# A post-norm decoder block on one core: one branch, wider score calls, heads rotated from PSUM, and new orders and banks

## The chip, the cores and the metric

The kernel runs on 1 core of one Trainium2 chip. The metric is device time in microseconds. The engines are TensorE (PE; its weight loads are PEld), VectorE (DVE), ScalarE (ACT), GpSimd (POOL) and SyncE (SP), which here only issues DMAs. Each executes its own instructions in program order and waits on semaphores for the others. TensorE writes to PSUM, eight banks of 128 x 512 float32.

## What is computed

Sixteen sequences of 128 tokens with 256 channels go through three sublayers, each followed by a residual and a layer normalisation:

```python
q = rope(rms_norm(x @ Wq.T + bq)) * q_gain      # 16 heads of 16
k = rope(rms_norm(x @ Wk.T + bk))               # 4 heads, each shared by 4 query heads
a = causal_softmax(q @ k.T / 4) @ v             # v = x @ Wv.T + bv
x1 = layernorm(x + a @ Wo.T + bo)
# mixer: the keys are x1, the values ctx; w = -exp(time_decay), u = time_first
y_t = (sum_{i<t} exp((t-1-i)w + k_i) ctx_i + exp(u + k_t) ctx_t) / (the same sums without ctx)
x2 = layernorm(x1 + y)
h = relu((x2 @ sign(up).T) * up_scale)          # 1024 wide
out = layernorm(x2 + (h @ sign(down).T) * down_scale * output_scale)
```

## The kernel before

The sequences go in eight pairs p = 0 to 7; a tile is 128 partitions by the pair's data (T = 2 sequences). For every engine the program holds a list, written out by hand, of steps of the pairs; several pairs are in flight at a time, and the lists fix the order. Waits are semaphore counts: `done` waits for a step of the pair, `freed` for a buffer's last reader one or two pairs back, `landed` for a DMA.

The steps of a pair, with the engine and the line of their main instruction:

- `project` (PE, L275 in float32, L281 for the bias): q, k and v of both sequences into two banks. `take_heads` (ACT, L889) copies q and k to `qk` in SBUF, `take_values` (L898) takes v, `squares` (L906) squares `qk`.
- `head_sums` (DVE, L1441), `first_guess` (ACT, L913, L916), `newton_rms` (DVE, L1446 to L1454): the RMS scale. `rope_cosines` (L1463), `rope_sines` (L1475, two halves), `rope_sum` (L1483), all DVE on `qk`. `scale_heads` (POOL, L1280) multiplies by the scale.
- `high_heads` (ACT, L922), `low_heads` (DVE, L1490), `swap_keys` (L1497): float16 high and low parts in `stack`. SP's `head_rows` transposes it by DMA into `rows` (L233).
- `scores` (PE): four calls a pair, m = 0 to 3, each for two of the eight groups of a pair's 16 heads. A group is four heads in one bank, made by 32-row matmuls of 512 columns, two for each group (L314), and then the causal mask is added by 64-row matmuls of 256 columns (L321). `exps` (ACT, L929) takes two banks, 1024 columns.
- `products` (PE, L341), `take_products` (ACT, L936), `attention_to_tokens` (PE, L351), `attend_norm` (DVE, L1504, L1508), `attention_to_channels` (PE, L360), `take_channels` (ACT, L943), `project_out` (PE, L367, L371), `residual` (DVE, L1517).
- Layer normalisation n = 0, 1, 2: `moments` (DVE, L1524, L1532), `inverse_root` (POOL, L1219, L1222), `normed` (DVE, L1544).
- Mixer: `x1_to_channels` (PE, L380), `keys` (ACT, L954), `keys_by_context` (POOL, L1259), `scan` (DVE, L1552), `mix` (DVE, L1562), `log_den` and `first_rec` (ACT, L961, L968), `den_by_rec` (POOL, L1266), `num_by_rec` (DVE, L1610), `refine` (DVE, L1572), `add_mixed` (DVE, L1579; the sum in channels), `mixed_to_tokens` (PE, L389).
- Feed-forward: `x2_to_channels` (PE, L397), `high_x2` (ACT, L974), `low_x2` (DVE, L1586); in four chunks n `ffn_up` (PE, L411), `relu` (ACT, L982), `high_bits` (ACT, L989), `low_bits` (DVE, L1594, for chunks 0, 1 and 3; POOL, L1272, for chunk 2), `ffn_down` (PE, L424); then `scale_out` (DVE, L1600), `add_out` (POOL, L1287), normalisation 2 and SP's `store`.

A flag that tells whether the gains are large chooses between two forms of the scores. TensorE's list is cut at each pair's scores, and every piece stands twice, under `pe.If` and `pe.Else`, eight times in all; here the plain form runs. VectorE has eight `dve.If` around a few instructions, which are passed over here. Loads of later pairs are issued from ScalarE's queue.

The banks are fixed for most steps:

```python
PJ, AC, WO, X1, ZT, X2, DN = 2, 5, 0, 4, 2, 5, 0
PV = (1, 5)
UP = (5, 5, 3, 3)
SC = (6, 0, 6, 6)
```

Of the kernel before, what the change touches and what calls it, by code (L numbers as in the profile page):

```python
# [16 lines left out]
H, KVH = 16, 4  # L17
HD = D // H
KVD = KVH * HD
NQK = H + KVH  # L20
DFF = 1024
# [6 lines left out]
VW = 32  # L28
BR = 97
HALF = S // 2  # L30
# [10 lines left out]


def active(p):

    return 0 <= p < PAIRS


def build(nc, x, xT, ctxT, wqkv, biases, gains, wo, decay_in, first_in, up, down, up_s, down_s, out_s,
          rope_cos, rope_sin, ident_in, out):
    with ExitStack() as ctx:  # L50
# [7 lines left out]

        wqkv_sb = sb("wqkv_sb", [128, NC, E])
        wo_sb = sb("wo_sb", [128, NC, D])  # L60
        bias_in = sb("bias_in", [BR, E + D])
        bias_rows = sb("bias_rows", [BR, E + D], BF16)
        bias_rest = sb("bias_rest", [BR, E + D])
        ones_b = sb("ones_b", [BR, 128], BF16)
        gain_in = sb("gain_in", [128, T, H])
# [9 lines left out]
        guard = sb("guard", [128, 1], I32)  # L75
        masked_f = sb("masked_f", [128, 2, REP, HALF])
        masked = sb("masked", [128, REP, HALF], BF16)
        later_f = sb("later_f", [128, 2, 2, S])
        later = sb("later", [128, 2, S], BF16)
        up_f = sb("up_f", [128, NC, DFF])  # L80
        up_sb = sb("up_sb", [128, NC, DFF], F16)
        dn_f = sb("dn_f", [128, NJ, D])
# [15 lines left out]
        xT_sb = sb("xT_sb", [128, 2, NC, T, S])  # L98
        x_sb = sb("x_sb", [128, 2, T, D])
        ctxT_sb = sb("ctxT_sb", [128, 2, NC, T, S])  # L100
        qk = sb("qk", [128, 2, T * NQK, HD])
        v_sb = sb("v_sb", [128, 2, T, KVH, VW])
        sq = sb("sq", [128, T * NQK, HD])
# [6 lines left out]
        msq = sb("msq", [128, T * NQK])  # L110
        vy3 = sb("vy3", [128, T * NQK])
        rscale = sb("rscale", [128, T * NQK])
        rope_a = sb("rope_a", [128, T * NQK, HD])
        rope_b = sb("rope_b", [128, T * NQK, HD])
        rot = sb("rot", [128, T * NQK, HD])
        qn = sb("qn", [128, T * NQK, HD])
        stack = sb("stack", [128, 2, BLOCKS, KVH, 2, HD], F16)
        rows = sb("rows", [128, 2, BLOCKS, 128], F16)
        maskq_f = sb("maskq_f", [128, REP, S])
# [3 lines left out]
        probs = sb("probs", [128, T * KVH, REP, 128])  # L123
        prec = sb("prec", [128, T, H])
        att_un = sb("att_un", [128, T, REP, S])
        att = sb("att", [128, T, H, HD])
        attT_sb = sb("attT_sb", [128, NC, T, 128])
        r1 = sb("r1", [128, T, D])
        x1 = sb("x1", [128, T, D])
        stats = [sb(f"stats{n}", [128, T, 6]) for n in range(3)]  # L130
# [52 lines left out]
        setup_dve = sem("setup_dve")  # L183
        setup_act = sem("setup_act")
        up_ready = sem("up_ready")
        dn_ready = sem("dn_ready")

        def done(eng, name, p, k=None):

# [1708 lines left out]
```

## Time and profile before

| | us |
|---|---|
| median of 3 runs | 252.61 |
| lowest and highest | 248.38, 254.39 |
| the profiled execution | 246.79 |
| its span, first to last instruction | 244.9 |
| busy: PE, DVE, ACT, POOL | 192.2, 184.3, 135.3, 88.4 |
| mean granted TensorE clock | 0.895 of 2.4 GHz |

An engine's busy time counts its recorded instructions, overlaps once. TensorE's records have modelled ends and overlap, so its busy time isn't its work at full rate; the start of one matmul to the start of the next is the better measure. "Idle before" is the engine's idle time ahead of an instruction, with what ended it; "issue" means that no engine or DMA shown released it.

### The profile page before, as it was taken

How to read it: one execution, taken by the hardware profiler on the slowest of the kernel's cores; microseconds unless marked ns; L12 is line 12 of the kernel's file. 1: busy time of each engine (PE TensorE's matmuls, PEld its weight loads, DVE VectorE, ACT ScalarE, POOL GpSimd, SP SyncE). 2: the span in 40 equal slices, each digit the busy share in tenths (PEclk: the TensorE clock that was granted, in tenths of full speed). 3: DMA queues.
4: the chain of work that ended last, by engine and by line, in shares of the span. 5: the costliest groups of instructions: out<-in, count | busy, mean ns of one | idle time of the engine just before them, and what ended most of it. 6: DMA issues, size and time to landing. Idle time of an engine off the chain costs nothing. (4 is left out here: it accounts for less than half of the span.)

```text
span 244.9 us, 3879 instructions
## 1 busy us (share of the span) xinstructions
PE 192.2 (78%) x1240; PEld 112.2 (46%) x1240; DVE 184.3 (75%) x399; ACT 135.3 (55%) x250; POOL 88.4 (36%) x109
## 2 busy tenths in 40 slices
PE   2675989959849995998979968995999776296960
PEld 1232134433423540664726534583377564174840
DVE  1788396847694496399994996899859998999542
ACT  1534668745626192758658646873667663346630
POOL 8330220130342033234341434266235554347152
PEclk9979659996895697799979999999799999979996
DMA  6697040151310070102400420024031001001111
GB/s 199 211 375 118 0 102 12 37 117 22 88 47 3 0 150 5 47 0 87 68 3 0 116 70 18 1 88 111 3 88 43 0 4 43 0 3 43 43 43 43
DMA packets 19207, 15.00 MB, mean 61 GB/s; under 512 B 14307, under 2 KB 14563, under 8 KB 18918
## 3 DMA queue, kind: packets, MB, share of 16 engines
q1 hardware_dynamic: 15856, 9.71, 14.2%
q10 hardware_dynamic: 3318, 4.83, 6.9%
q8 instruction: 24, 0.39, 0.7%
q14 instruction: 9, 0.07, 0.1%
HBM read 9.29 MB, written 2.10 MB: 46 GB/s over the span
## 5 line engine op out<-in xcount | busy, mean ns | idle before, releaser
L929 ACT ACTIVATE probs<-banks 128x1024 f32<-128x1024 f32 x32 | 32.4, 1021 | 21.6 <-PE banks L321 21.2
L314 PE MATMUL banks<-rows 32*128 32x512 f16 x128 | 23.2, 445 | 19.0 <-issue 15.9
L982 ACT ACTIVATE hid<-banks,ups_man 128x256 f32<-128x256 f32 x64 | 26.9, 473 | 20.1 <-PE banks L411 19.9
L275 PE MATMUL banks<-wqkv_sb,xT_sb 128*128 128x384 f32 x64 | 29.5, 617 | 7.9 <-DMA wqkv_sb<-wqkv_dram 4.5
L411 PE MATMUL banks<-x2hi,up_sb 128*128 128x256 f16 x128 | 31.7, 285 | 5.2 <-DVE x2lo L1586 3.2
L424 PE MATMUL banks<-dn_sb,hid_hi 128*128 128x256 bf16 x128 | 30.8, 281 | 5.6 <-DVE hid_lo L1594 4.5
L411 PE MATMUL banks<-x2lo,up_sb 128*128 128x256 f16 x128 | 31.6, 284 | 0.0
L424 PE MATMUL banks<-dn_sb,hid_lo 128*128 128x256 bf16 x128 | 30.6, 279 | 0.0
L1280 POOL TENSOR_TENSOR qn<-rot,rscale 128x640 f32<-128x640 f32 x8 | 11.2, 1404 | 43.3 <-DVE rscale L1454 40.1
L1266 POOL TENSOR_TENSOR newt<-ratio,rec 128x512 f32<-128x512 f32 x8 | 11.3, 1417 | 35.4 <-ACT rec L968 35.4
L275 PEld LDWEIGHTS banks<-wqkv_sb,xT_sb 128*128 128x128 f32 x64 | 14.8, 243 | 19.1 <-issue 11.2
L1552 DVE TENSOR_TENSOR_SCAN state<-dec_sb,ke 128x1032 f32<-128x1032 f32 x8 | 19.4, 2427 | 4.3 <-POOL ke L1259 4.1
L341 PE MATMUL banks<-probs,v_sb 128*32 128x512 f32 x128 | 20.5, 718 | 1.8 <-ACT probs L929 1.8
L989 ACT ACTIVATE hid_hi<-hid 128x512 f16<-128x512 f32 x32 | 19.9, 632 | 0.5 <-DVE r L1517 0.3
L1222 POOL TENSOR_TENSOR rstd<-veps,half_neg 128x2 f32<-128x2 f32 x24 | 19.1, 796 | 2.0
L1594 DVE TENSOR_TENSOR hid_lo<-hid,hid_hi 128x512 f16<-128x512 f32 x24 | 17.7, 744 | 2.8 <-ACT hid_hi L989 2.8
L424 PEld LDWEIGHTS banks<-dn_sb,hid_hi 128*128 128x128 f16 x128 | 12.8, 100 | 12.4 <-issue 5.1
L314 PEld LDWEIGHTS banks<-rows 32*128 32x128 f16 x128 | 4.0, 95 | 31.0 <-issue 23.2
L411 PEld LDWEIGHTS banks<-x2hi,up_sb 128*128 128x128 f16 x128 | 13.0, 101 | 10.9 <-DVE x2lo L1586 4.0
L1272 POOL TENSOR_TENSOR hid_lo<-hid,hid_hi 128x512 f16<-128x512 f32 x8 | 10.4, 1296 | 21.0 <-ACT hid_hi L989 21.0
L1287 POOL TENSOR_TENSOR r<-o,x 128x512 f32<-128x512 f32 x8 | 11.0, 1379 | 18.0 <-DVE o L1600 15.2
L1219 POOL TENSOR_SCALAR veps<-mv 128x2 f32<-128x2 f32 x24 | 8.7, 361 | 21.3 <-DVE mv L1532 20.3
(107 smaller groups left out, 388.0 us busy)
## 6 DMA issues: line engine op xcount, KB each, us to landing
out_dram<-outb SPq DMA_DIRECT2D x8, 256.0 KB, 2.0
xT_sb<-xT_dram ACTq DMA_DIRECT2D x6, 256.0 KB, 2.8
x_sb<-x_dram ACTq DMA_DIRECT2D x6, 256.0 KB, 2.7
ctxT_sb<-ctxT_dram ACTq DMA_DIRECT2D x6, 256.0 KB, 3.0
up_f<-up_dram SPq DMA_DIRECT2D x1, 1024.0 KB, 9.0
dn_f<-down_dram SPq DMA_DIRECT2D x1, 1024.0 KB, 10.7
xT_sb<-xT_dram SPq DMA_DIRECT2D x2, 256.0 KB, 3.3
x_sb<-x_dram SPq DMA_DIRECT2D x2, 256.0 KB, 7.0
```

The source lines that it names most:

```text
L275: nc.tensor.matmul(banks[:, PJ + t, 0:E], xT_sb[:, p % 2, c, t, :], wqkv_sb[:, c, :], start=(c == 0), stop=False)
L314: nc.tensor.matmul(banks[:, SC[m] + s], q[r:r + VW, kb, :], q[r:r + VW, HB * t:HB * t + REP, :].rearrange("p j s -> p (j s)"), start=(k == ...
L341: nc.tensor.matmul(banks[r:r + VW, PV[t], :], v_sb[:, p % 2, t, g, :], probs[:, KVH * t + g].rearrange("p j s -> p (j s)"), start=True, st ...
L411: mm = nc.tensor.matmul(banks[:, UP[n], s * T * S:(s + 1) * T * S], up_sb[:, c, j * 128:(j + 1) * 128], part[:, c, :, :].rearrange("p t s ...
L424: mm = nc.tensor.matmul(banks[:, DN, t * D:(t + 1) * D], part[:, j, t * S:(t + 1) * S], dn_sb[:, j, :], start=(j == 0 and t == 0 and m == ...
L929: nc.scalar.activation(probs[:, KVH * (m // 2) + m % 2:KVH * (m // 2) + m % 2 + 3:2].rearrange("p n j s -> p n (j s)"), banks[:, SC[m]:SC[ ...
L982: nc.scalar.activation(hid[:, j, :], banks[:, UP[n], (j % 2) * T * S:(j % 2 + 1) * T * S], ACT.Relu, scale=ups_man[:, j:j + 1]).then_inc(s ...
L989: nc.scalar.activation(hid_hi[:, 2 * n:2 * n + 2], hid[:, 2 * n:2 * n + 2], ACT.Copy)\
L1222: nc.gpsimd.tensor_tensor(rstd[n][:], veps[n][:], half_neg[:], ALU.pow)\
L1266: nc.gpsimd.tensor_tensor(newt[:], ratio[:, :, 1], rec0[:], ALU.mult).then_inc(sems["newt_done"], 1)
L1552: nc.vector.tensor_tensor_scan(state[:, 1:2 * W + 1], dec_sb[:].rearrange("p c a t s -> p (c a t s)"), ke[:].rearrange("p c a t s -> p (c ...
L1594: nc.vector.tensor_tensor(hid_lo[:, 2 * n:2 * n + 2], hid[:, 2 * n:2 * n + 2], hid_hi[:, 2 * n:2 * n + 2], ALU.subtract).then_inc(sems[f"l ...
```

## The change

- **One branch.** TensorE reads the flag once, ahead of project(2), and the rest of its list stands once under `pe.If` and once under `pe.Else`. VectorE's eight `dve.If` stay.
- **Four score groups per call.** `scores(p, t)` takes the four groups of one sequence into four banks, with the mask as 32-row matmuls of 128 columns; `exps(p, t, h)` still takes two banks.
- **Rope from PSUM.** `take_heads` and `qk` are gone: `squares`, `rope_cosines` and `rope_sines` read the projection's banks.
- **Mixer result turned to tokens.** `ny` is transposed, and `add_mixed` subtracts it from x1 in tokens, into `z` in SBUF; `moments` and `normed` of n = 1 read `z` and not PSUM.
- **Engines.** The table `ON` gives for each pair the engine (G for GpSimd, V for VectorE) of `scale_heads`, `keys_by_context`, the four `low_bits` and `add_out`. Of the 32 `low_bits` 25 go to GpSimd (8 before). `dec_sb` is made by GpSimd.
- **Orders, banks and buffers.** All lists are written anew, with a bank for each step and pair, and more copies of many buffers. `freed` is gone; explicit `done` lines in the lists stand for it. SP issues all loads. The constants' order at the start is changed, and up and down weights are staged in `hid`.

```diff
+        XT_N = 3
+        X_N = 3
+        CTX_N = 2
+        V_N = 3
...
+        PROBS_N = 3
...
+        R1_N = 2
+        X1_N = 2
+        MV_N = 2
+        KE_N = 2
+        Z_N = 2
+        X2_N = 3
+        HID_N = 2
+        R3_N = 2
+        OUT_N = 2
...
-        PJ, AC, WO, X1, ZT, X2, DN = 2, 5, 0, 4, 2, 5, 0
-        PV = (1, 5)
-        UP = (5, 5, 3, 3)
-        SC = (6, 0, 6, 6)
+        ON = dict(
+            qn_done="GGVVGGGG",
+            kv_done="VGGGGGGV",
+            lo0_done="GGGGGGVV",
+            lo1_done="GGGGGGVG",
+            lo2_done="GGGGGGVV",
+            lo3_done="GGGGGGVV",
+            r3_done="VGGVVVGV")
+        PJ = (0, 2, 4, 4, 6, 6, 6, 4)
+        SC = (((4, 2), (0, 6)), ((0, 2), (4, 2)), ((0, 4), (6, 0)), ((6, 4), (2, 4)),
+              ((6, 2), (4, 0)), ((6, 2), (6, 2)), ((4, 2), (6, 4)), ((0, 6), (2, 0)))
...
@@ SP @@
+            head_rows(0)
+            head_rows(1)
+            done(sp, "qkv_mm", 3)
+            load_xT(6)
+            head_rows(2)
+            done(sp, "r1_done", 0)
+            load_x(3)
+            done(sp, "scores_mm", 1)
+            head_rows(3)
+            done(sp, "qkv_mm", 4)
+            load_xT(7)
+            done(sp, "kv_done", 0)
+            load_ctx(2)
+            head_rows(4)
...
@@ TensorE @@
+            def scores(p, t, guarded):
+                b = (SC[p][t][0], SC[p][t][0] + 1, SC[p][t][1], SC[p][t][1] + 1)
...
+                for k, kb in enumerate((HB * t + REP, T * HB + t)):
+                    for g in range(KVH):
+                        r = VW * g
+                        nc.tensor.matmul(banks[:, b[g]], q[r:r + VW, kb, :],
+                                         q[r:r + VW, HB * t:HB * t + REP, :].rearrange("p j s -> p (j s)"),
+                                         start=(k == 0), stop=False)
...
+                for h in range(S // QTR):
+                    for g in range(KVH):
+                        r = VW * g
+                        mm[g] = nc.tensor.matmul(banks[:, b[g]].rearrange("p (j s) -> p j s", j=REP)
+                                                 [:, :, h * QTR:(h + 1) * QTR], later[r:r + VW, h, :], masked[r:r + VW],
+                                                 start=False, stop=(h == S // QTR - 1 and not guarded))
...
             project(0)
-            pe.wait_ge(sems["qk_out"], 1)
-            pe.wait_ge(sems["v_out"], 1)
             project(1)
...
+            def from_scores(guarded):
+                project(2)
+                done(pe, "sin_done", 2)
...
+                scores(0, 0, guarded)
+                scores(0, 1, guarded)
+                done(pe, "probs_done", 0, 1)
+                project(3)
...
+                scores(6, 1, guarded)
+                attention_to_channels(5)
+                products(6, 0)
+                project_out(5)
+                done(pe, "probs_done", 6)
+                ffn_up(0, 0)
+                ffn_up(0, 1)
...
+            with pe.If(plain):
+                from_scores(False)
+            with pe.Else():
+                from_scores(True)
-            with pe.If(guard_flag[0]):
-                from_scores_0(True)
-            with pe.Else():
-                from_scores_0(False)
...
@@ ScalarE @@
+            masks()
+            decay_rates()
+            squares(0)
+            now_gains()
+            take_values(0)
+            mean_log(0)
+            first_root(0)
+            squares(1)
+            take_values(1)
+            take_values(2)
+            high_heads(0)
...
+            done(act, "dn_mm", 1, 2)
+            high_bits(2, 1)
...
@@ VectorE @@
             split_biases()
             gains_constants()
+            small_constants()
             head_sums(0)
+            done(dve, "v_out", 0)
+            rope_cosines(0)
             rope_sines(0)
...
+                q = banks[:, PJ[p]:PJ[p] + T, 0:QK].rearrange("p t (h d) -> p t h d", d=HD)
+                nc.vector.tensor_tensor(rot[:, p % ROPE_N].rearrange("p (t h) d -> p t h d", t=T), q,
+                                        cos_sb[:].unsqueeze(1).unsqueeze(1).to_broadcast([128, T, NQK, HD]), ALU.mult)\
+                    .then_inc(sems["cos_done"], 1)
...
+                nc.vector.tensor_tensor(z[:, p % Z_N].rearrange("p t d -> p (t d)"), x1[:, p % X1_N].rearrange("p t d -> p (t d)"),
+                                        banks[:, YT[p]], ALU.subtract).then_inc(sems["z_done"], 1)
```

## Rows read from the trace of the kernel before

**Rows 1.** Busy time (and instructions) by stretch, then clock, DMA share, GB/s.
```profile
0.00:24.00 24.00, 13.55 (x30) 6.62 (x30) 15.59 (x39) 8.69 (x20) 9.46 (x22) 0.93 0.75 230
24.00:110.00 86.00, 73.25 (x399) 34.10 (x400) 58.15 (x128) 48.99 (x79) 19.59 (x21) 0.80 0.19 45
110.00:220.00 110.00, 90.61 (x691) 60.16 (x690) 96.39 (x198) 66.93 (x129) 48.59 (x53) 0.95 0.15 41
220.00:244.90 24.90, 14.74 (x124) 11.30 (x121) 14.21 (x36) 10.72 (x23) 10.73 (x13) 0.92 0.11 43
sum 244.90, PE 192.15 PEld 112.17 DVE 184.34 ACT 135.33 POOL 88.37; mean PE 48.04 PEld 28.04 DVE 46.09 ACT 33.83 POOL 22.09
```

**Rows 2.** Waits of TensorE: total us, times, longest.
```profile
PE banks L314 <- issue: 15.9, 7, 3.0
```

**Rows 3.** Timeline of TensorE, the scores after one branch: start, us, what, [idle before].
```profile
55.22 0.60 PE L314 MATMUL banks<-rows 32*128 32x512 f16 x4 [3.00 <-issue]
```

**Rows 4.** Timeline of VectorE, just after.
```profile
56.77 0.26 DVE L1504 RECIPROCAL prec<-banks 128x16 f32<-128x16 f32 x1 [3.88 <-PE banks L351]
```

**Rows 5.** Timeline of TensorE: a scores call, the next step, and a products call.
```profile
101.83 0.60 PE L314 MATMUL banks<-rows 32*128 32x512 f16 x4
102.37 0.39 PE L321 MATMUL banks<-masked,later 64*128 64x256 bf16 x4
102.69 0.28 PE L411 MATMUL banks<-x2hi,up_sb 128*128 128x256 f16 x1
...
118.43 1.07 PE L341 MATMUL banks<-probs,v_sb 128*32 128x512 f32 x8
```

**Rows 6.** Groups by line: operation, shapes, count; busy us, mean ns; idle before.
```profile
L1594 DVE TENSOR_TENSOR hid_lo<-hid,hid_hi 128x512 f16<-128x512 f32 x24 | 17.7, 744 | 2.8 <-ACT hid_hi L989 2.8
L1272 POOL TENSOR_TENSOR hid_lo<-hid,hid_hi 128x512 f16<-128x512 f32 x8 | 10.4, 1296 | 21.0 <-ACT hid_hi L989 21.0
L1610 DVE TENSOR_TENSOR guess<-ratio,rec 128x512 f32<-128x512 f32 x8 | 6.7, 840 | 0.0
L1483 DVE TENSOR_TENSOR rot<-rope_a,rope_b 128x640 f32<-128x640 f32 x8 | 6.5, 817 | 0.0
L889 ACT ACTIVATE qk<-banks 128x640 f32<-128x640 f32 x8 | 5.6, 702 | 16.5 <-PE banks L281 16.5
L1412 DVE TENSOR_SCALAR dec_sb<-dec_sb,tdec 128x516 f32<-128x516 f32 x2 | 1.9, 992 | 0.0
```

**Rows 7.** One line's instructions: duration ns min/median/max, first and last start us.
```profile
L1475 DVE TENSOR_TENSOR rope_b<-qk,sin_sb x16: 479/485/1566, 12.8 to 135.1; 128x320 f32<-128x320 f32 x16
```

**Rows 8.** Timeline of VectorE and GpSimd at 87 us.
```profile
86.96 1.97 DVE L1475 TENSOR_TENSOR rope_b<-qk,sin_sb 128x320 f32<-128x320 f32 x2
...
87.12 1.45 POOL L1266 TENSOR_TENSOR newt<-ratio,rec 128x512 f32<-128x512 f32 x1 [9.20 <-ACT rec L968]
```

**Rows 9.** Timeline at the start: TensorE's project(1) and first scores, ScalarE's high_heads(0).
```profile
12.20 4.51 PE L275 MATMUL banks<-wqkv_sb,xT_sb 128*128 128x384 f32 x8 [1.77 <-issue]
...
17.70 0.74 ACT L922 ACTIVATE stack<-qn 128x640 f16<-128x640 f32 x1
...
24.33 0.60 PE L314 MATMUL banks<-rows 32*128 32x512 f16 x4 [2.49 <-DMA rows<-stack]
```

**Rows 10.** DMA issues: KB each, median us to landing.
```profile
osc_b<-out_s_dram SPq DMA_DIRECT2D x1, 0.5 KB, 6.7
```

**Rows 11.** The chain that ended last: start us, us, what.
```profile
225.53 1.91 PE banks L424 x16
227.44 0.89 PE banks L411 x8
...
228.72 0.47 ACT hid L982
...
234.92 0.64 ACT hid_hi L989
...
236.33 1.06 PE banks L424 x8
```

More of the change, by code:

```diff
@@ L217, in build @@
+        MASKS = 8
+        GUARDS = 3
         block = ctx.enter_context(nc.Block())
@@ L1663, in _ @@
+            keys_by_context(0)
+            newton_rms(4)
+            with dve.If(guarded):
+                row_maxima(3)
+            scan(0)
+            done(dve, "attT_tr", 1)
+            attend_norm(2, 0)
+            mix(0)
+            low_heads(4)
+            swap_keys(4)
+            head_sums(5)
             num_by_rec(0)
+            done(dve, "v_out", 5)
+            rope_cosines(5)
             residual(1)
-            moments(0, 1, r1)
-            refine(0)
-            head_sums(4)
@@ new lines, in _ @@
+            attend_norm(3, 0)
+            rope_sum(5)
+            done(dve, "rscale_done", 5)
+            head_sums(6)
+            done(dve, "v_out", 6)
+            rope_cosines(6)
+            rope_sines(6)
+            residual(2)
+            with dve.If(guarded):
+                row_maxima(4)
+            attend_norm(3, 1)
+            low_heads(5)
+            moments(0, 2)
+            add_mixed(0)
+            newton_rms(6)
+            moments(1, 0)
+            swap_keys(5)
+            normed(0, 2)
@@ new lines, in _ @@
+            newton_rms(7)
+            done(dve, "z_done", 1)
+            normed(0, 3)
+            low_x2(0)
+            mix(2)
+            low_heads(7)
+            done(dve, "x1_done", 3)
+            residual(5)
+            swap_keys(7)
+            moments(0, 5)
+            num_by_rec(2)
+            moments(1, 1)
+            attend_norm(6, 0)
+            refine(2)
+            with dve.If(guarded):
+                row_maxima(7)
+            attend_norm(6, 1)
+            scan(3)
+            normed(1, 1)
@@ new lines, in _ @@
+            done(dve, "ny_done", 2)
+            mix(3)
+            add_mixed(2)
+            low_x2(1)
+            moments(1, 2)
+            num_by_rec(3)
+            normed(0, 4)
+            refine(3)
+            normed(1, 2)
+            scale_out(0)
+            add_mixed(3)
+            add_out(0)
+            done(dve, "z_done", 3)
+            normed(0, 5)
+            moments(1, 3)
+            moments(2, 0)
+            scan(4)
+            residual(6)
+            normed(1, 3)
+            moments(0, 6)
@@ new lines, in _ @@
+            num_by_rec(5)
+            normed(2, 0)
+            refine(5)
+            scan(6)
+            normed(1, 4)
+            add_mixed(5)
+            mix(6)
+            moments(1, 5)
+            done(dve, "out_done", 0)
+            scale_out(2)
+            normed(0, 7)
+            num_by_rec(6)
+            low_x2(4)
+            done(dve, "r3_done", 2)
+            normed(1, 5)
+            keys_by_context(7)
+            moments(2, 2)
+            refine(6)
+            scan(7)
@@ new lines, in _ @@
+            add_mixed(6)
+            low_x2(5)
+            mix(7)
+            moments(1, 6)
+            normed(2, 1)
+            landed(dve, "stored", 0)
+            normed(2, 2)
+            done(dve, "out_done", 1)
+            scale_out(3)
+            num_by_rec(7)
+            add_out(3)
+            refine(7)
+            done(dve, "r3_done", 3)
+            normed(1, 6)
+            moments(2, 3)
+            add_mixed(7)
+            low_x2(6)
+            moments(1, 7)
+            done(dve, "out_done", 2)
```

1904 lines of the change are left out of this document (870 added, 1034 removed).

## The prediction

> **What bounds the kernel now.** I read the busy times by stretch first [rows 1]: the start up to the first scores, an early half (24 to 110 us), a late half (110 to 220), and the end. Over the span of 244.9 us TensorE is busy 192.15, VectorE 184.34, GpSimd 88.37. None is full, so the question is which one is short where. VectorE is busy 15.6, 58.2, 96.4 and 14.2 us in the four stretches, so it is idle 8.4, 27.9, 13.6 and 10.7 us, 60.6 in all. In the late half it is busy 88% of the time: that half is VectorE's. The early half isn't: VectorE is busy 68%, TensorE is recorded busy 85% at a granted clock of 0.80, between its levels of 1.2 and 2.4 GHz (the late half has 0.95). There TensorE and the waits on it set the pace.
>
> The waits say which. The longest wait of TensorE itself is 15.9 us ahead of L314, the scores, in seven pieces, and no engine released it ("issue") [rows 2]. L314 is what follows each `pe.If`. The timeline shows one: TensorE stops for 3.00 us and starts scores(2, 0) at 55.22 [rows 3]; VectorE then stands for 3.88 us until 56.77, for a transposition queued behind those scores [rows 4]. Two more such stalls in the early half are of this size, so it holds some 8.8 us of the 15.9.
>
> **The change part by part.** I count VectorE's work, then its idle time in each stretch; the sum is the span.
>
> *VectorE's work.* Before, it does 24 of the 32 `low_bits`, after it 7: 17 fewer at 744 ns [rows 6] is -12.6. It takes over `scale_heads` twice, priced like the sum of the same 640 columns, 817 ns [rows 6]: +1.6; `keys_by_context` twice and `add_out` five times, each two operands of 512 columns as in L1610, 840 ns [rows 6]: +5.9. The two multiplications that made `dec_sb`, 1.9 us [rows 6], go to GpSimd. Rotations read PSUM instead of the copy in SBUF; no row shows that form, and other operations with one PSUM operand stand near the same price per column, so I count nothing and bound it by 10% of some 2.8 us a pair, 2 us either way. Mixer, moments and normalisations keep their counts. Sum: 184.3 [rows 1] - 12.6 + 1.6 + 5.9 - 1.9 = 177.3 us.
>
> *The start.* Two things are put in front of the first heads. `small_constants` and `decay_rates` now stand before them on VectorE and ScalarE and wait for the parameters; the last of these took 6.7 us to land [rows 10] and is issued behind one more load, so I expect it near 12 us: about 1 us late. And ScalarE has `take_values(2)` ahead of `high_heads(0)`. It needs project(2), behind project(1) and the one branch. project(1) took 4.51 us at the slow clock before [rows 9]; now it can follow project(0) at once (about 10.4 to 14.9), then up to 3 us of branch [rows 3], then 3 to 4.5 us of project(2): ScalarE reaches `high_heads(0)` near 21.7 instead of 17.70 [rows 9]. Behind it wait `low_heads`, `swap_keys` and SP's transposition of the rows; the first scores move from 24.33 [rows 9] to about 28.5, and VectorE's idle time here from 8.4 to 12.6. If project(2) runs at full clock and the branch is hidden, it is 2 us less; if the parameters come late, 3 more.
>
> *Branches.* Eight become one, and that one is counted in the start above. In the early half 8.8 us of stalls go with their 3.88-like waits on VectorE. In the late half 7.1 us go, but VectorE has other work there; I credit a third.
>
> *Score groups.* A call of two groups takes 0.54 us for four matmuls of 512 columns and 0.32 for four masks (101.83, 102.37, 102.69) [rows 5]: 0.86, four times a pair, 27.5 us in all. A call of four groups has eight matmuls and sixteen masks of 128 columns, twice a pair. Lower bound: all four row groups run together, as the four column groups of L341 do (eight records of 512 columns in 1.07 us from 118.43 [rows 5]); then 0.86 a call, 13.8 in all. Upper bound: still two at a time, 2 x 0.54 + 16 x 0.08 = 2.36 a call, 37.8 in all. I take the matmuls as fully together and the masks at 0.50, since sixteen weight loads are many: 1.04 a call, 16.6, so TensorE wins 10.9, half of it in the early stretch: 5.4. The upper bound costs 10.3 instead.
>
> *Heads from PSUM.* The copy `qk`, eight times 702 ns on ScalarE [rows 6], goes; for the four pairs of the early half it shortens the path to the rows by 2.8 us. Its price is that the bank stays taken until VectorE's rotations are through; the rotating banks cover that, and without them project would wait some 2 us a pair.
>
> *Buffers, banks and orders.* Three copies of xT, x and v, two of r1, x1, ke, hid and r3, and banks chosen by pair take away waits for a buffer. They also let attention of later pairs run ahead: the first feed-forward matmul stands behind scores(6, 1). I give this 3 us of the early idle and 2 of the late.
>
> *Mixer turned, moved loads.* `ny` is transposed instead of the sum, and z is subtracted from x1 in tokens: same counts, nothing. All loads now stand in SP's queue between the transpositions; `head_rows(3)` to (7) wait behind loads, whose own waits (r1, kv, projections of earlier pairs) are over by then. Cover: pairs run ahead by two; without it each row transposition moves by the wait in front of it.
>
> *Idle time after.* Start 12.6. Early: 27.9 - 8.8 - 5.4 - 2.8 - 3 = 7.9. Late: 13.6 - 2.4 - 2 = 9.2. End: 10.7, less about 1.7 as pair 7's `add_out` goes to VectorE: 9.0. Sum 38.7, and 177.3 + 38.7 = 216.0 us of span. The profiled execution took 246.79 us with a span of 244.9, so 1.9 lie around it: 217.9. The three timed runs have a median of 252.61, 2.4% above the profiled one; at that ratio it would be 223. I put down 220.
>
> *GpSimd and the shared path.* Its `low_bits` rise from 8 to 25, 17 x 1.296 = 22.0 us more, against nine instructions it gives up (some 11.7 at the same price): 88.4 [rows 1] becomes about 99 of 216 us. It isn't full, but it holds VectorE: two rotations of 485 ns median (maximum 1566 [rows 7]) took 1.97 us from 86.96, where GpSimd's multiplication began at 87.12 [rows 8]. So a meeting costs VectorE about 1.0 us. GpSimd has net eight more wide instructions; meetings so far are a few of each kind, so I expect 2 us more, within the rounding from 217.9 to 220. The Trainium skill (page "SBUF — State Buffer", section "SBUF: two separate sides") speaks against this part: the shared port pair is an exclusive lock, and the one that comes second is blocked for the other's whole instruction. The trace agrees with 1.97 us; if all 17 additional `low_bits` blocked VectorE for their length, the sum would be 22 us higher, near 240.
>
> **The rivals.**
>
> 1. *Fuller engines.* With two more pairs in flight VectorE's middle idle time falls to 5 us: 177.3 + 12.6 + 5 + 9 + 1.9 = 206. For: the late half was 88% busy already. Against: in-order queues never ran that full over a long stretch here.
> 2. *Score groups stay two at a time, and the start is later.* TensorE loses 10.3 instead of winning 10.9; with half of that early and 3 us later start: 218 + 11 + 3 = 232. For: the four matmuls of L314 that a call has now overlap by two [rows 5]. Against: those of L341 overlap by four.
> 3. *GpSimd's held port.* Each additional `low_bits` finds VectorE in an operation with two operands: 218 + 22 = 240, and with the wait of each TensorE chunk for 1.3 instead of 0.74 us, 17 x 0.55 = 9 more: 249, no change. For: [rows 7, 8]. Against: the 24 `low_bits` on VectorE average 744 ns, near an undisturbed one.
> 4. *The late feed-forward becomes a chain (slower).* The eight feed-forwards start when about half of VectorE's work is done, near 112 us. There is one hid_hi and one hid_lo, so `high_bits` waits for ffn_down of the pair before. If the four chunks of a pair didn't overlap, each would take 0.87 up, two casts with ReLU of 0.47, 0.64 for the high bits [rows 11], 1.3 for the low ones [rows 6] and 0.87 down, some 4.6 us, 18 a pair: 112 + 8 x 18 + 7 = 263. It decides from 16.5 us a pair (251). Against: at the end of the kernel before, the down projection of pair 6 and both projections of pair 7, interleaved, 96 matmuls, went through from 225.53 to 237.39, 12 us, with the same single hid_hi and hid_lo [rows 11].
>
> **How the numbers follow.** Forecast (210 to 230) 0.52; fuller engines (198 to 210) 0.18; rival 2 (230 to 241) 0.14; held port (242 to 257) 0.09; chain (above 257) 0.07. A measurement of this kernel tells about 2%, 5 us, from no change; the three runs shown lie 2.4% apart. Faster: 0.52 + 0.18 + 0.14 = 0.84; same 0.09; slower 0.07. The range 202 to 245 leaves out the chain, most of the held port and the lower third of rival 1, about 0.2.
>
> **What would show it.** Right: no "issue" wait of 2 to 3 us ahead of scores after the first; first scores between 26 and 31 us; a scores call of four groups near 1.0 us; VectorE's work near 177 and over 85% busy between 40 and 200; GpSimd near 99. Wrong: scores calls above 1.5 us; TensorE waiting for hid_lo from GpSimd for more than 10 us in all; VectorE's work above 185, which is the held port; feed-forwards more than 14 us apart. If VectorE's idle time in the middle stays above 30 us without branches, the branches were cover for other waits, and the forecast fails from there.

## The result, and the profile after

The changed kernel takes 213.2 us (median of 10 runs, 211.6 to 214.9) beside 250.1 us (10 runs) of the kernel before on the same chip: ratio 0.862, 95% interval 0.857 to 0.866. It is faster by 36.9 us. The profiled execution has a span of 213.3 us. Some executions, among them the profiled ones of this kernel and of three runs below (one branch alone, eight branches, copied heads), take over 1.5% longer than the fastest of the same kernel; the ratios are formed without such executions, the medians with them.

Busy time by stretch (the stretch, its length, PE, PEld, DVE, ACT and POOL busy with instructions, granted clock, DMA share, GB/s), which answers to [rows 1]:

```profile
0.00:24.00 24.00, 11.05 (x30) 5.89 (x30) 15.68 (x45) 11.65 (x25) 8.58 (x21) 0.89 0.71 249
24.00:110.00 86.00, 73.83 (x717) 42.63 (x718) 77.64 (x180) 60.96 (x103) 22.72 (x28) 0.95 0.35 71
110.00:190.00 80.00, 60.82 (x490) 48.28 (x490) 75.67 (x125) 46.15 (x94) 62.72 (x56) 0.91 0.05 17
190.00:213.30 23.30, 15.00 (x135) 12.74 (x132) 18.97 (x44) 11.20 (x25) 8.45 (x12) 0.92 0.16 59
sum 213.30, PE 160.69 PEld 109.55 DVE 187.96 ACT 129.96 POOL 102.47; mean PE 40.17 PEld 27.39 DVE 46.99 ACT 32.49 POOL 25.62
```

The early stretch has changed its character: in the same 86 us TensorE has 717 recorded matmuls instead of 399 (a pair's scores are 48 of them instead of 32, so a part of this is the smaller masks), at a granted clock of 0.95 instead of 0.80, and VectorE is busy 77.6 us instead of 58.2. VectorE's idle time is 8.3, 8.4, 4.3 and 4.3 us, 25.3 in all where it was 60.6. Its work has not fallen: 188.0 us after 184.3.

TensorE's waits (total us, times, longest), which answer to [rows 2]:

```profile
PE banks L415 <- DMA rows<-stack: 12.0, 2, 10.7
PE banks L502 <- DVE x L1514: 6.9, 3, 4.2
PE banks L534 <- POOL hid_lo L1247: 6.7, 5, 2.9
PE banks L415 <- issue: 1.5, 1, 1.5
```

Seven stalls of 15.9 us ahead of the scores are one of 1.5, and that one stands behind no branch: TensorE's list waits there for VectorE's `residual`, which ends at 63.66 us, and the scores start at 63.76. What TensorE waits for now is the first rows and, late, VectorE's x and GpSimd's low bits.

TensorE's timeline at the start and at one scores call (start, us, line, tile, count, [idle before]), which answers to [rows 5, 9]:

```profile
9.36 2.74 PE L376 MATMUL banks<-wqkv_sb,xT_sb 128*128 128x384 f32 x8
...
13.17 1.23 PE L376 MATMUL banks<-wqkv_sb,xT_sb 128*128 128x384 f32 x3 [0.74 <-issue]
...
26.99 1.04 PE L415 MATMUL banks<-rows 32*128 32x512 f16 x8 [10.66 <-DMA rows<-stack]
...
36.43 0.61 PE L415 MATMUL banks<-rows 32*128 32x512 f16 x8
36.87 0.39 PE L422 MATMUL banks<-masked,later 32*128 32x128 bf16 x16
37.19 0.66 PE L453 MATMUL banks<-id_f,att_un 128*128 128x128 f32 x4
```

project(1), from 9.36, takes 2.74 us at a granted clock of 1.00; before it took 4.51 at 0.62. ScalarE's `high_heads(0)` comes 2.0 us later than in [rows 9]:

```profile
19.70 0.74 ACT L873 ACTIVATE stack<-qn 128x640 f16<-128x640 f32 x1 [2.99 <-POOL qn L1228]
```

Four score groups take 0.76 us from 36.43 to 37.19, less than two groups took before (0.86), and less than the lower bound of the prediction.

Groups by line (count; busy us, mean ns; idle before), which answer to [rows 6, 7], and for one line the shortest, median and longest instruction in ns:

```profile
L1514 DVE TENSOR_SCALAR x<-z,mv,rstd 128x256 f32<-128x256 f32 x16 | 13.4, 877 | 1.4 <-POOL rstd L1221 0.8 <-POOL r L1253 0.6
L1446 DVE TENSOR_TENSOR rope_b<-banks,sin_sb 128x320 f32<-128x320 f32 x16 | 7.0, 480 | 0.0
L1247 POOL TENSOR_TENSOR hid_lo<-hid,hid_hi 128x512 f16<-128x512 f32 x25 | 33.9, 1376 | 3.8 <-ACT hid_hi L933 3.8
```
```profile
L1514 DVE TENSOR_SCALAR x<-z,mv,rstd x16: 403/1203/1353, 81.4 to 192.8; 128x256 f32<-128x256 f32 x16
```

The same line of the kernel before, where x came from PSUM:

```profile
L1544 DVE TENSOR_SCALAR x<-banks,mv,rstd 128x256 f32<-128x256 f32 x16 | 8.0, 540 | 2.4 <-POOL rstd L1222 2.3
```
```profile
L1544 DVE TENSOR_SCALAR x<-banks,mv,rstd x16: 535/540/545, 73.8 to 223.9; 128x256 f32<-128x256 f32 x16
```

From SBUF the second normalising takes 403 ns at its shortest, and the median is three times that; from PSUM all 16 took 535 to 545 ns. Most of these instructions stand in the stretch in which GpSimd is busy 78% of the time.

### The profile page after: what moved, and what is told of

Its sections match the earlier page's. It is cut to its first block, busy times and chain, and to the rows that moved or that the text cites. A ratio compares the mean times of both kernels' runs of the same rounds, so it can differ in the third digit from the quotient of the medians.

```text
span 213.3 us, 3915 instructions
## 1 busy us (share of the span) xinstructions
PE 160.7 (75%) x1368; PEld 109.5 (51%) x1368; DVE 188.0 (88%) x390; ACT 130.0 (61%) x246; POOL 102.5 (48%) x115
## 4 chain that ended last, share of the span: by engine, by line
PE 37%; DVE 25%; POOL 11%; issue 9%; ACT 8%; DMA 6%; SPq 2%; POOLq 0%; DVEq 0%; ACTq 0%
PE banks L376 7%; PE banks L443 6%; PE banks L475 5%; PE banks L534 5%; POOL hid_lo L1247 4%; DVE x L1514 4%; PE banks L518 4%; DMA osc_b<-out_s_dram 4%; DVE ratio L1535 3%; PE banks L415 3%; POOL rstd L1221 3%; ACT probs L880 3%; ACT hid L927 2%; DMA rows<-stack 2%; DVE hid_lo L1578 2%
## 5 line engine op out<-in xcount | busy, mean ns | idle before, releaser
L1247 POOL TENSOR_TENSOR hid_lo<-hid,hid_hi 128x512 f16<-128x512 f32 x25 | 33.9, 1376 | 3.8 <-ACT hid_hi L933 3.8
L927 ACT ACTIVATE hid<-banks,ups_man 128x256 f32<-128x256 f32 x64 | 26.4, 476 | 13.4 <-PE banks L518 13.3
L518 PE MATMUL banks<-x2hi,up_sb 128*128 128x256 f16 x128 | 29.6, 276 | 2.9 <-DVE x2lo L1571 2.9
L376 PE MATMUL banks<-wqkv_sb,xT_sb 128*128 128x384 f32 x64 | 25.6, 548 | 5.5 <-DMA wqkv_sb<-wqkv_dram 4.5
L518 PE MATMUL banks<-x2lo,up_sb 128*128 128x256 f16 x128 | 29.5, 276 | 0.0
L415 PE MATMUL banks<-rows 32*128 32x512 f16 x128 | 10.7, 409 | 14.7 <-DMA rows<-stack 12.0
L443 PE MATMUL banks<-probs,v_sb 128*32 128x512 f32 x128 | 16.8, 604 | 1.4 <-ACT probs L880 1.2
L518 PEld LDWEIGHTS banks<-x2hi,up_sb 128*128 128x128 f16 x128 | 12.7, 99 | 6.4 <-DVE z L1565 1.9
L1228 POOL TENSOR_TENSOR qn<-rot,rscale 128x640 f32<-128x640 f32 x6 | 7.8, 1294 | 17.1 <-DVE rscale L1421 11.8
L1535 DVE SCALAR_TENSOR_TENSOR ratio<-ke,now_gain,state 128x512 f32<-128x512 f32 x16 | 15.6, 1013 | 0.0
L475 PE MATMUL banks<-wo_sb,attT_sb 128*128 128x256 f32 x64 | 15.1, 379 | 0.0
L1514 DVE TENSOR_SCALAR x<-z,mv,rstd 128x256 f32<-128x256 f32 x16 | 13.4, 877 | 1.4 <-POOL rstd L1221 0.8
```

Of the source, the lines that this page charges most:

```text
L376: nc.tensor.matmul(banks[:, b + t, 0:E], xT_sb[:, p % XT_N, c, t, :], wqkv_sb[:, c, :], start=(c == 0), stop=False)
L443: nc.tensor.matmul(banks[r:r + VW, PV[p][t], :], v_sb[:, p % V_N, t, g, :], probs[:, (T * p + t) % PROBS_N, g].rearrange("p j s -> p (j s) ...
L475: mm = nc.tensor.matmul(banks[:, WO[p], t * D:(t + 1) * D], attT_sb[:, c, t, :], wo_sb[:, c, :], start=False, stop=(t == T - 1 and c == NC ...
L518: mm = nc.tensor.matmul(banks[:, UP[p][n], s * T * S:(s + 1) * T * S], up_sb[:, c, j * 128:(j + 1) * 128], part[:, c, :, :].rearrange("p t ...
L927: nc.scalar.activation(hid[:, p % HID_N, j, :], banks[:, UP[p][n], (j % 2) * T * S:(j % 2 + 1) * T * S], ACT.Relu, scale=ups_man[:, j:j + ...
L1247: nc.gpsimd.tensor_tensor(hid_lo[:, 2 * n:2 * n + 2], hid[:, p % HID_N, 2 * n:2 * n + 2], hid_hi[:, 2 * n:2 * n + 2], ALU.subtract).then_i ...
```

## The experiments

Each run has runs of the kernel before beside it on its chip (medians 247.5 to 251.1 us). Parts of the change were done alone or undone, and then VectorE was given less work in several ways. What was expected of a run stands in the quoted block ahead of its result.

**One branch alone, in the kernel before.** The eight steps stand behind one `pe.If`; order, banks and engines are those of before.

```diff
+            def every_pair(guarded):
+                for step in (from_scores_0, from_scores_1, from_scores_2, from_scores_3, from_scores_4, from_scores_5,
+                             from_scores_6, from_scores_7):
+                    step(guarded)
+
             with pe.If(guard_flag[0]):
-                from_scores_0(True)
+                every_pair(True)
             with pe.Else():
-                from_scores_0(False)
-            with pe.If(guard_flag[0]):
...
+                every_pair(False)
```

> The kernel before with its eight pe.If joined into one, nothing else. Theory (stalls of 15.9 us in all go, and in the early half nearly all of that reaches the end, in the late half a third): the issue wait ahead of L314 falls from 15.9 to under 4 us and the time by 9 to 13 us, ratio 0.95 to 0.965. Rival (the stalls were cover: whoever waits behind them would have waited for something else): the issue wait goes as well, but the time falls by under 4 us, ratio above 0.985.

Measured: 222.6 us (219.5 to 224.1), ratio 0.895 [0.884, 0.907], 25 us faster. Both theories had it far too small. Its early stretch:

```profile
24.00:110.00 86.00, 76.78 (x528) 39.52 (x528) 73.02 (x169) 61.19 (x105) 28.18 (x29) 0.96 0.26 55
```

The clock is 0.96 with nothing else changed, and a project matmul of this stretch averages 494 ns instead of 601. (Over whole executions it is 0.94 to 0.96 in the four of this kernel and 0.88 to 0.90 in the seven of before.) On the timelines the first scores of pairs 1 to 7 come 2.2, 5.2, 8.4, 13.4, 18.1, 21.9 and 25.3 us earlier than before: 3.6 us for each branch on average (2.2 to 5.0), in the late half as in the early one. What stands behind a stall can be read too. From scores(2, 0) to the start of `project_out` the steps are the same before and with one branch:

```profile
55.22 0.60 PE L314 MATMUL banks<-rows 32*128 32x512 f16 x4 [3.00 <-issue]
...
62.87 2.29 PE L371 MATMUL banks<-wo_sb,attT_sb 128*128 128x256 f32 x8
```
```profile
49.98 0.60 PE L314 MATMUL banks<-rows 32*128 32x512 f16 x4
...
55.29 1.89 PE L371 MATMUL banks<-wo_sb,attT_sb 128*128 128x256 f32 x8
```

They take 7.65 us behind the stall and 5.31 without it; before, the granted clock was 0.68 from 55.20 to 59.70 us and 0.63 from there to 65.00. So this stall cost TensorE 3.00 us of wait and 2.3 us of slower matmuls; a part of such losses is made up later, as the average of 3.6 us shows.

**Eight branches, in the kernel after.** The list is cut at the scores of each pair, with an Else each; nothing else is touched.

```diff
             with pe.If(plain):
-                from_scores(False)
+                from_scores_0(False)
             with pe.Else():
-                from_scores(True)
+                from_scores_0(True)
+            with pe.If(plain):
+                from_scores_1(False)
...
```

> The changed kernel with its list cut at each pair's scores into eight pe.If, nothing else. Theory (VectorE is 88% busy and has work of other pairs, so it covers most of a stall of 2 to 3 us on TensorE): seven new issue waits, some 14 us on TensorE, but only 4 to 8 us on the time, ratio to before 0.875 to 0.895. Rival (the one branch is the main gain): 13 us or more, ratio above 0.91.

Measured: 237.4 us (236.1 to 239.9), ratio 0.961 [0.954, 0.969]: 24 us of the 36.9 are gone, seven branches at 3.5 each on average. TensorE's waits, and the early stretch of this run:

```profile
PE banks L415 <- issue: 16.6, 8, 3.6
...
PE banks L422 <- issue: 3.1, 1, 3.1
PE banks L376 <- issue: 2.7, 1, 2.7
```
```profile
24.00:110.00 86.00, 64.52 (x518) 34.40 (x518) 59.89 (x137) 46.12 (x75) 14.65 (x18) 0.84 0.30 62
```

The "issue" waits and the low clock (0.84) are back, and VectorE stands again (59.9 us busy). The rival, that the one branch is the main gain, holds from both sides.

**Eight branches without the other form.**

```diff
             with pe.If(plain):
                 from_scores_0(False)
-            with pe.Else():
-                from_scores_0(True)
             with pe.If(plain):
                 from_scores_1(False)
...
```

> As e2 (eight pe.If in the changed kernel), but the pe.Else with the guarded form is left out, so that each branch passes over no code; for large gains this kernel would do nothing on TensorE. Theory (the price is the loading of code behind a jump over a long body): the issue waits ahead of L415 go, and the time is within 2 us of the changed kernel, ratio to before 0.855 to 0.87, with about 13 code loads (q8) and not 25. Rival (the branch itself stops the engine: the comparison and the emptied queues): as e2, ratio 0.94 to 0.97.

Measured: 213.4 us (213.1 to 213.9), ratio 0.868 [0.858, 0.878], that of the changed kernel. So a branch as such costs nothing here. The queue that loads the engines' code (packets, MB, share of the DMA engines' time), in the order before, eight branches in the kernel after, eight without the other form, after:

```profile
q8 instruction: 24, 0.39, 0.7%
```
```profile
q8 instruction: 25, 0.41, 0.7%
```
```profile
q8 instruction: 11, 0.18, 0.4%
```
```profile
q8 instruction: 13, 0.21, 0.4%
```

With one branch in the kernel before it is 11 packets too. In the trace of before each of the six stalls of 1.7 us or more ahead of the scores begins within 1.2 us of such a load (the loads begin at 52.34, 71.04, 91.93, 121.48, 144.22 and 168.18 us and take 1.0 to 1.4 us). So skipping a body costs loads, and TensorE stands while they come. The Trainium skill (page "Runtime: NRT & Kernel Launch", section "Instruction fetch mechanics") says that a taken branch to a target outside the pages at hand forces a fetch before execution goes on; these counts and the 16.6 us of "issue" agree.

**Score groups one after the other.** The order of the loops is swapped, so that all matmuls of one row group follow each other.

```diff
-                for k, kb in enumerate((HB * t + REP, T * HB + t)):
-                    for g in range(KVH):
+                for g in range(KVH):
+                    for k, kb in enumerate((HB * t + REP, T * HB + t)):
```

> The changed kernel with the loops of a scores call turned round: each group's two matmuls and four masks follow each other on the same rows, so four groups no longer run at a time. If the matmuls lose their overlap a call goes from 0.76 us to some 8 x 0.21 + 16 x 0.05 = 2.5 us, 28 us more of TensorE's time in sixteen calls. Theory (VectorE sets the time, TensorE has slack): under 10 us more, ratio to before below 0.90. Rival (TensorE sets the early half, so four groups are worth what they save there): 15 us or more, ratio above 0.92.

Measured: 214.2 us (213.7 to 214.8), ratio 0.869 [0.862, 0.875], at most 1 us more than after (213.2, and 213.8 in its second set of runs). But a call is hardly longer:

```profile
35.43 0.62 PE L415 MATMUL banks<-rows 32*128 32x512 f16 x8
35.88 0.43 PE L422 MATMUL banks<-masked,later 32*128 32x128 bf16 x16
36.23 0.66 PE L453 MATMUL banks<-id_f,att_un 128*128 128x128 f32 x4
```

0.80 us where after has 0.76, and not the 2.5 that the expectation works from: in this order the groups keep their overlap. So the run shows that the order within a call doesn't matter, and not what four groups in a call are worth; that stays unmeasured.

**Heads copied to SBUF again.** ScalarE copies the projection to `qk` as before; squares and rotations read that.

```diff
+                nc.scalar.activation(qk[:, p % 2].rearrange("p (t h) d -> p t (h d)", t=T), banks[:, PJ[p]:PJ[p] + T, 0:QK],
+                                     ACT.Copy).then_inc(sems["qk_out"], 1)
...
-                q = banks[:, PJ[p]:PJ[p] + T, 0:QK].rearrange("p t (h d) -> p t h d", d=HD)
...
+                nc.vector.tensor_tensor(rot[:, p % ROPE_N], qk[:, p % 2],
+                                        cos_sb[:].unsqueeze(1).to_broadcast([128, T * NQK, HD]), ALU.mult)\
```

> The changed kernel with the copy of q and k to SBUF on ScalarE put back: squares and rotations read the copy, TensorE's bank is free once the copy and v are out. Theory (ScalarE has room, the copy adds 0.7 us to the path of each pair's heads): 1 to 3 us more, ratio 0.865 to 0.875. Rival (banks held through the rotations cost what the copy costs): within 1 us, ratio 0.857 to 0.866.

Measured: 221.8 us (218.9 to 222.7), ratio 0.895 [0.877, 0.914]: 8.6 us more than after by the medians, some 7 by the ratios (0.868 for the eight branches without the other form, on the same chip), and more than either side expected. Rotations by the sines in this run:

```profile
L1452 DVE TENSOR_TENSOR rope_b<-qk,sin_sb x16: 474/483/1566, 15.9 to 99.2; 128x320 f32<-128x320 f32 x16
```

Their mean is 740 ns; from PSUM it is 480, and none of the 16 takes more than 481. The same two rotations, after and in this run, each begun half a us behind the same multiplication of GpSimd (qn, from 18.39 and 18.44 us, of 1.28 and 1.72 us):

```profile
18.89 0.88 DVE L1446 TENSOR_TENSOR rope_b<-banks,sin_sb 128x320 f32<-128x320 f32 x2
```
```profile
18.95 1.97 DVE L1452 TENSOR_TENSOR rope_b<-qk,sin_sb 128x320 f32<-128x320 f32 x2
```

So reading PSUM not only saves the copy: it takes the rotations out of GpSimd's way. That is not the whole price. The first scores come up to 1.6 us later than after until 65 us and 5.7 us later from 84 us on. In between TensorE waits 2.14 us ahead of one scores call and 1.66 us for VectorE's att, which stands behind two rotations of 2.87 us; behind these waits the granted clock falls to 0.62 and 0.64, and a `project` takes 4.54 us where after has 2.85, a `project_out` 2.90 where after has 1.89. This is read from one execution.

**Constants behind the first heads.** `small_constants`, `decay_rates`, `now_gains` and `decays` stand some steps later on their engines.

```diff
-            decay_rates()
             squares(0)
-            now_gains()
...
             high_heads(0)
...
+            decay_rates()
+            now_gains()
```

> The changed kernel with small_constants, decay_rates, now_gains and decays moved behind the first heads, as the kernel before had them. Theory (the wait for osc_b, 3.1 us on VectorE and 3.6 on ScalarE, delays the first rows and with them all): first scores at about 23.5 us and not 27, the time falls by 2.5 to 3.5 us, ratio 0.845 to 0.855. Rival (VectorE's list makes up for it, as the start has other work): under 1 us.

Measured: 213.0 us (212.5 to 214.5), ratio 0.868 [0.856, 0.880]. The first scores come at 25.42 us and not at 23.5. In the kernel after they came at 26.99, but with the start unchanged they also came at 26.45 (after again) and 25.52 (the first run with a multiply on ScalarE, below). So the move brings the first scores 0 to 1.6 us, and the time doesn't change.

**Low bits back on VectorE.** 19 of GpSimd's 25 go to VectorE, which then has 26.

```diff
-            lo0_done="GGGGGGVV",
-            lo1_done="GGGGGGVG",
+            lo0_done="VVVVVVVV",
+            lo1_done="VVVVVVVV",
...
-            lo3_done="GGGGGGVV",
+            lo3_done="VVVVVVVV",
```

> The changed kernel with 19 of GpSimd's 25 low_bits on VectorE (26 of 32, before had 24), put into its list where GpSimd began them in the trace. Theory (each low_bits on GpSimd holds VectorE's two-operand work for part of its length): VectorE's work rises by 19 x 0.68 = 13 us for the new instructions and falls by some 8 us for what is no longer held, the time rises by 3 to 8 us, ratio 0.875 to 0.895. Rival (plain count of VectorE's work, no holding): 12 us or more, ratio above 0.91. Second rival (holding costs all that the move saves): within 2 us, ratio 0.855 to 0.870.

Measured: 215.1 us (213.3 to 216.1), ratio 0.870 [0.862, 0.879], at most 2 us more, as the second rival has it. Two of its groups:

```profile
L1559 DVE TENSOR_TENSOR hid_lo<-hid,hid_hi 128x512 f16<-128x512 f32 x26 | 21.3, 828 | 1.7 <-ACT hid_hi L933 1.1 <-POOL r L1253 0.6
L1495 DVE TENSOR_SCALAR x<-z,mv,rstd 128x256 f32<-128x256 f32 x16 | 7.5, 506 | 0.6 <-POOL rstd L1221 0.6
```

VectorE does 19 operations more, some 15.7 us at 828 ns, and its work is 189.2 us against 188.0. What the move to GpSimd took from VectorE it gave back in longer instructions (x from z 877 ns, here 506).

**Shorter low bits on GpSimd.** Each of its 25 takes 32 of 256 columns; the low parts of the others stay zero, so this kernel leaves a part of the computation out.

```diff
-                nc.gpsimd.tensor_tensor(hid_lo[:, 2 * n:2 * n + 2], hid[:, p % HID_N, 2 * n:2 * n + 2],
-                                        hid_hi[:, 2 * n:2 * n + 2], ALU.subtract).then_inc(signal(f"lo{n}_done", p), 1)
+                nc.gpsimd.tensor_tensor(hid_lo[:, 2 * n:2 * n + 2, 0:SHORT], hid[:, p % HID_N, 2 * n:2 * n + 2, 0:SHORT],
+                                        hid_hi[:, 2 * n:2 * n + 2, 0:SHORT], ALU.subtract).then_inc(signal(f"lo{n}_done", p), 1)
```

> The changed kernel whose 25 low_bits on GpSimd cover only 32 of 256 columns of each row block (the other low parts stay zero: that part of the computation is left out), so that GpSimd holds its path some 0.3 us and not 1.3 at a time. Theory (the 10.7 us by which VectorE's work came out above 177 is held time): VectorE's work falls from 188 by 6 to 10 us, its L1514 x<-z from 877 ns towards 407, and the time by 5 to 9 us, ratio 0.825 to 0.845. Rival (the extra work is the new forms themselves): VectorE's work stays above 185, the time falls by under 3 us.

Measured: 199.5 us (198.3 to 200.5), ratio 0.810 [0.800, 0.820], 14 us less.

```profile
110.00:190.00 80.00, 70.55 (x610) 58.76 (x608) 74.84 (x154) 56.72 (x119) 45.49 (x64) 0.98 0.08 28
sum 214.00, PE 156.57 PEld 108.36 DVE 173.32 ACT 129.80 POOL 80.90; mean PE 39.14 PEld 27.09 DVE 43.33 ACT 32.45 POOL 20.22
```
```profile
L1516 DVE TENSOR_SCALAR x<-z,mv,rstd 128x256 f32<-128x256 f32 x16 | 6.2, 426 | 0.8 <-POOL rstd L1222 0.8
```

VectorE's work, with the same instructions, is 173.3 us, 14.6 less, and x from z averages 426 ns. So GpSimd's low bits do hold VectorE. The Trainium skill (page "SBUF — State Buffer", section "SBUF: two separate sides") gives the pair of ports that VectorE and GpSimd share to one of them for its whole instruction; the 403 and 1203 ns agree. Whether the 14 us of time come from VectorE's freed work is another question, since this run also shortens GpSimd's queue and the way to the down projection, and TensorE's granted clock in the late stretch is 0.98 where after has 0.91. The last runs ask that.

**Normalising's multiply on ScalarE.** The first of them moves x from z, the second also moves outb, and the constants as in the run on them; VectorE keeps one small product per pair and normalising. The third is the kernel after again.

```diff
+                for t in range(T):
+                    nc.scalar.activation(x2[:, p % X2_N, t], z[:, p % Z_N, t, :], ACT.Identity,
+                                         scale=rstd[1][:, p % MV_N, t:t + 1], bias=nmr[:, p % MV_N, t:t + 1])
...
-            normed(1, 0)
+            minus_mean(0)
```

> The kernel after, with the second normalising's multiply (x from z, 16 instructions of 877 ns on VectorE, 13.4 us) put on ScalarE as an Identity with a scale and a bias per token; VectorE keeps one small product (about 0.2 us) for each pair. If VectorE's held work is what sets the time (theory), its work falls by about 11.8 us to 176 and the time by 5 to 10 us, to 203 to 208; ScalarE's work rises from 130 to about 138. If the chain from z through the rows to the transposes sets the time instead (rival), the extra step and ScalarE's queue add about 1 us for each pair: 213 to 221.

> As the run before, and the third normalising's multiply too (outb from r, 16 instructions of 557 ns, 8.9 us) on ScalarE, and the constants behind the first heads. VectorE's work falls by a further 7 us or so, to about 169. Theory: a further 3 to 6 us off the time, less what the tail loses, since the last two outputs then wait for one more step (about 0.4 us) : 198 to 206. Rival: the tail and ScalarE's queue eat it up, and the time stays within 2 us of the run before.

> The kernel after once more, unchanged, beside the two versions of it on the same chip: 213 us by the median, 211.5 to 215.

Measured: 212.1 us (211.7 to 212.4), ratio 0.874 [0.870, 0.878]; 213.2 us, 0.876 [0.869, 0.884]; and after again 213.8 us, 0.882 [0.871, 0.893]. VectorE's work is 180.4 and 175.4 us beside 188.2, a smaller fall than expected (to 176 and 169), and the time is 1.7 and 0.6 us less, within what these intervals leave open. The theory, 5 to 10 us and a further 3 to 6, fell.

**Both at once.** The 19 low bits go to VectorE as in the run on them, in the version with both multiplies on ScalarE: the edits are those two diffs together.

> Both moves at once: the 19 low parts of the hidden rows on VectorE, as in the run with the low parts there, and the second and third normalising's multiply on ScalarE with the constants behind the first heads, as in the run with the output rows there. GpSimd then works about 77 us and VectorE about 175 (189.2 of the run with the low parts on VectorE, less 15.6 for the 32 multiplies, plus 2.5 for the small products). If either engine's work is enough to hold the time up, so that each move alone only handed the bound to the other engine (theory), both together bring 203 to 208 us. If the order of the chains sets the time and no engine's work does (rival), it stays at 211 to 215.

Measured: 214.9 us (213.6 to 215.3), ratio 0.868 [0.862, 0.874]. Its late stretch:

```profile
110.00:190.00 80.00, 63.24 (x505) 50.12 (x505) 69.59 (x133) 54.85 (x115) 40.23 (x40) 0.91 0.05 18
```

VectorE is idle 10.4 us there where it was 4.3. Over the span its work is 177.9 us and GpSimd's 76.7, both lower than after, and the time is the same. So less work on these two engines is not enough to bring the time down; the chains through the engines' queues are what is left. That is argued by exclusion: each move also puts a step into another queue (ScalarE's work is 145.2 us here, 130.0 after), and no run shortened a chain alone with the whole computation kept. One such chain, in the kernel after: the timelines of GpSimd, VectorE and TensorE around one normalising of z (its moments end at 148.91 us):

```profile
149.13 1.15 POOL L1247 TENSOR_TENSOR hid_lo<-hid,hid_hi 128x512 f16<-128x512 f32 x1
150.24 1.54 POOL L1236 TENSOR_TENSOR ke<-ke,ctxT_sb 128x512 f32<-128x512 f32 x1
151.86 0.19 POOL L1218 TENSOR_SCALAR veps<-mv 128x2 f32<-128x2 f32 x1
152.14 1.26 POOL L1221 TENSOR_TENSOR rstd<-veps,half_neg 128x2 f32<-128x2 f32 x1
153.48 1.57 POOL L1218 TENSOR_SCALAR veps<-mv 128x2 f32<-128x2 f32 x1
155.13 0.69 POOL L1221 TENSOR_TENSOR rstd<-veps,half_neg 128x2 f32<-128x2 f32 x1
155.79 3.47 POOL L1247 TENSOR_TENSOR hid_lo<-hid,hid_hi 128x512 f16<-128x512 f32 x3
```
```profile
155.87 2.38 DVE L1514 TENSOR_SCALAR x<-z,mv,rstd 128x256 f32<-128x256 f32 x2 [0.80 <-POOL rstd L1221]
```
```profile
158.30 1.11 PE L502 MATMUL banks<-id_f,x 128*128 128x128 f32 x4 [4.23 <-DVE x L1514]
```

The moments wait 6.2 us in GpSimd's queue, behind a low part, the keys and another normalising, until the rstd of 155.13; then the multiply starts beside GpSimd's low bits and takes 2.38 us for two. TensorE stands 4.23 us, and its down projection's matmuls follow each other at 0.21 us behind that wait (from 159.21) where they did at 0.11 from 150.42. Putting the multiply on ScalarE leaves the wait for rstd as it is; TensorE's longest wait for x is still 3.7 us.

## Why the prediction came out as it did

The time (220, measured 213.2) and the direction held; the sum behind them did not hold in its largest terms, and two misses cancelled, so the nearness of the number is in part luck.

- **Branches: mis-sized, 11.2 us credited (8.8 early, a third of 7.1 late), 25 measured alone and 24 undone.** The step that failed is "VectorE has other work there; I credit a third", and with it the price of a branch as its wait alone. A branch cost 3.5 to 3.6 us on average: with one branch alone 13.4 us came by the first scores of pair 4 and 11.9 behind them, where 2.4 had been credited. Of the 3.6, 2.3 are wait (15.9 over seven); behind the wait the matmuls ran at a lower granted clock (2.3 us more behind the stall of 3.00; 601 against 494 ns over the stretch). How much of the rest the clock makes isn't fixed: with eight branches in the kernel after the "issue" waits alone are 19 of the 24 us. The 0.80 of [rows 1] had been read, and not priced.
- **Score groups: mis-sized.** 1.04 us a call forecast, 0.76 measured, so rival 2 fell. The 5.4 us of gain were not measured, as the run that was to take the overlap away left it in place (0.80 us a call).
- **Heads from PSUM: mis-sized.** 2.8 us forecast for the path and nothing for VectorE's work; 7 to 9 measured when undone, with the sines at 480 ns instead of 626.
- **Mixer in tokens: "same counts, nothing" failed.** z now lies in SBUF, and x from z averages 877 ns where x from PSUM took 540: 16 x 337 ns = 5.4 us more of VectorE's work; the shortest takes 403 ns, and with the short low bits the mean is 426.
- **VectorE's work: 177.3 forecast, 188.0 measured.** The 2 us allowed for GpSimd's held port were too few by some 11, the 5.4 above among them: shortening the low bits took 14.6 us off this work. The named sign "above 185" came, and the sentence "meetings so far are a few of each kind, so I expect 2 us more" failed. The rival that hung on the sign (249 us) did not come: VectorE was busy 151.3 of the 160 us from 40 to 200, and its longer instructions seem to have filled time in which it would have waited otherwise, as less work alone didn't shorten the last runs.
- **Idle time: 38.7 forecast, 25.3 measured.** With the work 10.7 too low and the idle time 13.4 too high the span came out at 216.0 for 213.3. The form of the sum was at fault too: the last four runs have VectorE's work between 175 and 188 us and times within 3 us.
- **The start: 28.5 forecast, 26.99 measured, by another path.** project(2) took 2.84 us and the branch stood 0.74, as the 2 us of reserve said. But `take_values(2)`, the step that was to hold `high_heads(0)`, was through at 16.72 us, and `high_heads(0)` then waited another 2.99 us for GpSimd's qn. That product waits for VectorE's rotations, which stand behind the constants; these came late as forecast (ScalarE waited for them until 12.74 us). It mattered little for the end: with the constants moved the time didn't change.
- **Buffers, banks and orders.** Not run apart. From one branch alone (222.6) to after (213.2) lie 9.3 us, about what the heads from PSUM cost when undone (7 to 9); that leaves little for the rest together, the wider score calls included, unless parts of it cancel.
- **Rivals.** The late chain (263) did not decide: the eight down projections start 12.7 us apart on average (112.4 to 201.0), under the 14 of the sign. But waits of its kind are there: TensorE waits 6.7 us for low bits and 6.9 for x, and the run with short low bits shows 14 us. How these 14 divide between VectorE's longer instructions, GpSimd's queue, the low bits' own length and TensorE's clock stays open; no run took one of them away without the others.

No run with the whole computation is faster than the kernel after by more than the intervals tell apart: the best took 212.1 beside 213.8 us.

## What to carry to other kernels

Price a stall of TensorE by the shift of the work behind it, pair by pair, and not by the gap alone: behind a gap of 3.00 us the next steps took 7.65 us where they take 5.31. When operations move between VectorE and GpSimd, ask which of them read SBUF only: putting one operand in PSUM kept the rotations at 480 ns beside GpSimd's multiplications, and taking one out of PSUM made the normalising 877 where it was 540. An engine that is busy 95% of a stretch need not set its time; take some of its work away before building a sum on it. When a part is undone, read from the trace that it is undone: the score groups kept their overlap in the other order, and the time alone doesn't tell.

## What the runs showed of the hardware

A conditional in TensorE's list costs nothing measurable where no long body has to be skipped (213.4 us with eight), and some 3.5 us on average where one does. Eight score matmuls on four row groups and sixteen masks took 0.76 us together, where four and four on two groups took 0.86; with each group's matmuls one behind the other it was 0.80. A small operation can be held like a wide one: GpSimd's veps of 128x2 took 0.19 us at 151.86 and 1.57 at 153.48, where VectorE's scan ran from 152.77 to 155.07.
